# Half-height products gathered, narrow products padded, and the engine orders regrouped in a pipelined vision layer

## The edit

Projections are split in two functions, the whole-height products and the half-height remainders. The remainders of the query-key, output and value projections now stand together behind the whole-height products of all three, and the branch scores (f1, also half height) follow them. Output and last projection each use one PSUM bank (W1) in place of two, and values use W0. The bias product (3 rows) and the maxima product of the branches (9 rows) are given zeros up to 128 rows. The turn of the normalised tokens (a1) moves to bank Z, the transpose of the maxima (bt) to bank X. The last projection (f4) runs ahead of the three value rounds, which stand together. The orders of TensorE, ScalarE, VectorE, GpSimd and of SyncE's copies are regrouped.

```diff
 BANK_USERS = {
     "X": [("b1", B, "maxn", 2), ("b2", B, "maxn", 4), ("b3", B, "maxn", 6), ("b4", B, "maxn", 8),
-          ("e1", DE, "fmaxn", 4)],
-    "Y": [("c1", C, "cexp", 2), ("f1", F, "fexp", 2), ("c2", C, "cexp", 4), ("c3", C, "cexp", 6),
+          ("bt", B, "mT_ready", 1), ("e1", DE, "fmaxn", 4)],
+    "Y": [("c1", C, "cexp", 2), ("c2", C, "cexp", 4), ("f1", F, "fexp", 2), ("c3", C, "cexp", 6),
           ("c4", C, "cexp", 8)],
-    "Z": [("a2", A, "qk_sum", 1), ("d2", DE, "fz_read", 1), ("p", C, "y_read", 2)],
-    "W0": [("y1", DE, "yn_ready", 1), ("a1", A, "xnT_ready", 1), ("cp", DE, "h2_ready", 1), ("v", A, "v_ready", 1),
-           ("d1", DE, "xn2T_ready", 1), ("vg", DE, "gl_ready", 1), ("f4", F, "res_ready", 1)],
-    "W1": [("y1", DE, "yn_ready", 1), ("y2", DE, "ynT_ready", 1), ("e2", F, "fmT_ready", 1),
-           ("cp", DE, "h2_ready", 1), ("v", A, "v_ready", 1), ("f2", F, "comb_ready", 1), ("f3", F, "combT_ready", 1),
-           ("bt", B, "mT_ready", 1), ("f4", F, "res_ready", 1)],
+    "Z": [("a1", A, "xnT_ready", 1), ("a2", A, "qk_sum", 1), ("d2", DE, "fz_read", 1), ("p", C, "y_read", 2)],
+    "W0": [("y1", DE, "yn_ready", 1), ("e2", F, "fmT_ready", 1), ("v", A, "v_ready", 1), ("d1", DE, "xn2T_ready", 1),
+           ("vg", DE, "gl_ready", 1)],
+    "W1": [("y1", DE, "yn_ready", 1), ("y2", DE, "ynT_ready", 1), ("cp", DE, "h2_ready", 1), ("f2", F, "comb_ready", 1),
+           ("f3", F, "combT_ready", 1), ("f4", F, "res_ready", 1)],
...
-        W16 = W[:, 1, :].bitcast(BF16)
+        W16 = W[:, 0, :].bitcast(BF16)
+        X16 = X[:, 0, :].bitcast(BF16)
...
-        sel16 = sb("sel16", [9, E, TB], BF16)
+        sel16 = sb("sel16", [128, E, TB], BF16)
...
-        ones16 = sb("ones16", [PARTS, TB], BF16)
-        fvgb16 = sb("fvgb16", [PARTS, D + GATE], BF16)
+        ones16 = sb("ones16", [128, TB], BF16)
+        fvgb16 = sb("fvgb16", [128, D + GATE], BF16)
+        fmT = sb("fmT", [128, 2, T], BF16)
...
                         stacks(st, 1, "qk_mid")
-                    if st.active(DE):
-                        crossings(st)
-                    if st.active(A):
                         stacks(st, 2, "qk_lo")
                     if st.active(B):
                         maxima(st)
+                    if st.active(DE):
+                        crossings(st)
                     if st.active(F):
...
                         causal_c(st, 0)
-                    if full[F]:
-                        causal(st, F, fprobs, "fexp", "fmasked")
-                    if full[DE]:
-                        deviation_second(st)
                     if full[NEXT]:
                         deviation_first(st)
                     if full[C]:
                         causal_c(st, 1)
                     if full[DE]:
-                        bias_last(st)
+                        deviation_second(st)
+                    if full[F]:
+                        causal(st, F, fprobs, "fexp", "fmasked")
+                    if full[A]:
+                        lows(st)
                     if full[C]:
                         causal_c(st, 2)
-                    if full[A]:
-                        lows(st)
                     if full[B]:
                         split_b(st)
                     if full[C]:
                         causal_c(st, 3)
+                    if full[DE]:
+                        bias_last(st)
...
-                def two_blocks(xT, w, done):
-
-                    for b, rows in enumerate((LOW, HIGH)):
-                        whole_part(W[0:TB, b, 0:D], rows, block_rows(xT, b), w, True)
-                    for b, rows in enumerate((LOW, HIGH)):
-                        side_part(W[0:TB, b, 0:D], rows, block_rows(xT, b), w).then_inc(sem[done], 1)
+                def blocks(bank, width):
+                    return [W[0:TB, bank, b * width:(b + 1) * width] for b in range(2)]
+
+                def blocks_whole(bank, rows, xT, w, width):
+
+                    for b, to in enumerate(blocks(bank, width)):
+                        whole_part(to, rows, block_rows(xT, b), w, b == 0)
+
+                def block_side(bank, rows, xT, w, width, b, done):
+                    side_part(blocks(bank, width)[b], rows, block_rows(xT, b), w).then_inc(sem[done], 1)
...
-                def f4(st):
-                    st.wait_bank(pe, sem, "W0", "f4")
+                def f4_whole(st):
                     st.wait_bank(pe, sem, "W1", "f4")
                     wait_ready(pe, st, "combT_ready", F)
-                    two_blocks(combT, wp, "fin_ps")
+                    blocks_whole(1, LOW, combT, wp, D)
+
+                def f4_side(b):
+                    block_side(1, LOW, combT, wp, D, b, "fin_ps")
...
-                    st.wait_bank(pe, sem, "W1", "bt")
+                    st.wait_bank(pe, sem, "X", "bt")
                     wait_ready(pe, st, "m_parts", B)
                     for b in range(2):
-                        mm = nc.tensor.transpose(W16[0:2 * PARTS * HEADS, b * TB:(b + 1) * TB], mpad[:, b, :],
+                        mm = nc.tensor.transpose(X16[0:2 * PARTS * HEADS, b * TB:(b + 1) * TB], mpad[:, b, :],
                                                  ident16[0:TB, 0:TB])
...
-                def cp(st):
-                    st.wait_bank(pe, sem, "W0", "cp")
+                def cp_whole(st):
                     st.wait_bank(pe, sem, "W1", "cp")
                     wait_ready(pe, st, "ynT_ready", DE)
-                    two_blocks(ynT, wproj, "proj_ps")
+                    blocks_whole(1, LOW, ynT, wproj, D)
+
+                def cp_side(b):
+                    block_side(1, LOW, ynT, wproj, D, b, "proj_ps")
 
                 def a1(st):
-                    st.wait_bank(pe, sem, "W0", "a1")
+                    st.wait_bank(pe, sem, "Z", "a1")
                     wait_ready(pe, st, "xn_ready", A)
-                    turned(W[:, 0, :], xn).then_inc(sem["xnT_ps"], 1)
-
-                def a2(st):
+                    turned(Z[:, 0, :], xn).then_inc(sem["xnT_ps"], 1)
+
+                QK_SIDES = (LOW, LOW, HIGH, HIGH)
+
+                def qk_part(part, c, *start):
+                    return part(Z[0:DH, c // 2, c % 2 * T:(c % 2 + 1) * T], QK_SIDES[c],
+                                [wqk[k][:, c * DH:(c + 1) * DH] for k in range(2)], [xnT[:, k, :] for k in range(2)],
+                                *start)
+
+                def qk_whole(st):
                     st.wait_bank(pe, sem, "Z", "a2")
                     wait_ready(pe, st, "xnT_ready", A)
-                    to = [Z[0:DH, c // 2, c % 2 * T:(c % 2 + 1) * T] for c in range(4)]
-                    weights = [[wqk[k][:, c * DH:(c + 1) * DH] for k in range(2)] for c in range(4)]
-                    x = [xnT[:, k, :] for k in range(2)]
-                    sides = (LOW, LOW, HIGH, HIGH)
                     for c in range(4):
-                        whole_part(to[c], sides[c], weights[c], x, c % 2 == 0)
-                    for c in (0, 2, 1, 3):
-                        mm = side_part(to[c], sides[c], weights[c], x)
-                        if c % 2 == 1:
-                            mm.then_inc(sem["qk_ps"], 1)
+                        qk_part(whole_part, c, c % 2 == 0)
+
+                def qk_sides():
+
+                    for c in (0, 2):
+                        qk_part(side_part, c)
+                    for c in (1, 3):
+                        qk_part(side_part, c).then_inc(sem["qk_ps"], 1)
+
+                def v_whole(st):
                     st.wait_bank(pe, sem, "W0", "v")
-                    st.wait_bank(pe, sem, "W1", "v")
-                    two_blocks(xnT, wv, "v_ps")
+                    blocks_whole(0, HIGH, xnT, wv, D)
+
+                def v_side(b):
+                    block_side(0, HIGH, xnT, wv, D, b, "v_ps")
 
                 def d1(st):
                     st.wait_bank(pe, sem, "W0", "d1")
                     wait_ready(pe, st, "xn2_ready", DE)
                     turned(W[:, 0, :], xn2).then_inc(sem["xn2T_ps"], 1)
 
-                def d2(st):
+                F_SIDES = (LOW, LOW, HIGH)
+
+                def fqk_part(part, c, *start):
+                    flat_z = Z[:, :, :].rearrange("p a n -> p (a n)")
+                    return part(flat_z[:, c * SPACE:c * SPACE + T], F_SIDES[c],
+                                [fqk[k][:, c * MAIN:(c + 1) * MAIN] for k in range(2)],
+                                [xn2T[:, k, :] for k in range(2)], *start)
+
+                def d2_whole(st):
                     st.wait_bank(pe, sem, "Z", "d2")
                     wait_ready(pe, st, "xn2T_ready", DE)
-                    flat_z = Z[:, :, :].rearrange("p a n -> p (a n)")
-                    to = [flat_z[:, c * SPACE:c * SPACE + T] for c in range(3)]
-                    weights = [[fqk[k][:, c * MAIN:(c + 1) * MAIN] for k in range(2)] for c in range(3)]
-                    x = [xn2T[:, k, :] for k in range(2)]
-                    sides = (LOW, LOW, HIGH)
```

(188 more changed lines are left out.)

3 lines of the change are left out of this document (1 added, 2 removed).

## What the kernel has to compute

```python
h = tok(x) @ W + b                              # 64 x 196 tokens of 192
h = h + attn(layernorm(h))                      # 12 heads of 16, causal, relative term
h = h + ffn(layernorm(h))                       # below

def ffn(x):                                     # three attention branches, gated
    gate = softmax(relu(x @ Wg1 + bg1) @ Wg2 + bg2)
    w_e  = softmax of the two largest gates, placed back on the 3 branches
    q, k = split(x @ Wqk + bqk)                 # 3 branches of 64
    v_e  = x @ Wv[e] + bv[e]
    q_0  = depthwise convolution of q_0 along the tokens
    y_e  = causal softmax(q_e k_e^T / 8) @ v_e
    return concat(y_e * w_e) @ Wp + bp
```

## Baseline

| | us |
|---|---|
| median of 3 runs | 2053.0 (2045.84 to 2064.68) |
| profiled execution | 2052.46 |
| its span | 2050.6 |
| TensorE busy in it | 1809.1 (88%) |
| VectorE busy | 1296.5 (63%) |
| GpSimd busy | 875.8 (43%) |
| ScalarE busy | 859.8 (42%) |
| mean granted TensorE clock | 0.929 of full |

### Its profile

How to read it: one execution, slowest core, us unless ns; L and a number is a source line. 1 busy time by engine, 2 the same in 40 slices (tenths; PEclk the granted TensorE clock), 3 DMA queues, 4 the chain that set the end, 5 groups by cost and what they waited for, 6 DMA issues and landing times.

```text
span 2050.6 us, 50204 instructions
## 1 busy us (share of the span) xinstructions
PE 1809.1 (88%) x16884; PEld 1463.1 (71%) x16884; DVE 1296.5 (63%) x3943; ACT 859.8 (42%) x1985; POOL 875.8 (43%) x2315
## 2 busy tenths in 40 slices
PE   7999479999898989898989999898999898999986
PEld 7999367777676767776767777677777677777765
DVE  7211347767676767676667667566767676677653
ACT  0000135545454545454545545445544454455441
POOL 1000145545454545454455545445544454455441
PEclk9999679999998999999999989899999999999995
DMA  8777121112122212122222112221212222221110
GB/s 295 249 248 264 44 62 48 54 52 56 49 57 57 57 44 58 45 57 56 57 57 54 51 39 57 57 57 45 57 47 55 55 57 57 57 55 50 41 28 11
DMA packets 159356, 148.42 MB, mean 72 GB/s; under 512 B 30096, under 2 KB 154000, under 8 KB 154768
## 3 DMA queue, kind: packets, MB, share of 16 engines
q1 hardware_dynamic: 144976, 135.62, 22.7%
q10 hardware_dynamic: 14144, 9.64, 1.5%
HBM read 64.00 MB, written 19.27 MB: 41 GB/s over the span
## 4 chain that ended last, share of the span: by engine, by line
PE 56%; DVE 12%; POOL 8%; issue 8%; ACT 2%; SPq 1%; POOLq 0%; DMA 0%; DVEq 0%; ACTq 0%
PE Z L791 15%; PE W L791 14%; PE X L791 12%; PE Y L791 7%; PE W L860 5%; POOL parts L697 3%; DVE qkrest L1287 3%; DVE mxb L1263 3%; DVE fmx L1325 2%; DVE mx L1270 2%; ACT parts L1086 2%; PE W L934 1%; POOL mpad L725 1%; SPq L613 1%; PE W L787 1%
## 5 line engine op out<-in xcount | busy, mean ns | idle before, releaser
L1103 ACT ACTIVATE probs<-Y 98x490 f32<-98x490 f32 (+1 forms) x512 | 247.7, 540 | 261.1 <-PE Y L791 261.1
L1263 DVE TENSOR_REDUCE mxb<-X 98x5 f32<-98x490 f32 (+1 forms) x512 | 291.1, 609 | 49.7 <-PE X L791 36.7
L663 POOL TENSOR_TENSOR rstd<-vare,mhalf 98x2 f32<-98x2 f32 x128 | 89.2, 697 | 421.3 <-DVE vare L1246 421.3
L682 POOL TENSOR_SCALAR_AFFINE_SELECT probs<-probs 98x294 f32<-98x294 f32 x512 | 216.2, 445 | 0.0
L679 POOL TENSOR_TENSOR hold<-mhalf 98x1 f32<-98x1 f32 x320 | 81.8, 256 | 272.4 <-ACT fprobs L1095 161.7
L791 PE MATMUL X<-maskn,ident 98*98 98x294 bf16 (+2 forms) x704 | 147.5, 301 | 50.2 <-DVE fmx L1325 25.3
L747 POOL TENSOR_TENSOR fnegative<-nought,fmx 98x6 f32<-98x6 f32 x64 | 13.1, 205 | 393.3 <-DVE fmx L1325 393.3
L791 PE MATMUL Z<-xnT,tables 128*96 128x196 f32 (+1 forms) x1024 | 159.2, 350 | 0.6 <-ACT xnT L1086 0.6
L1325 DVE TENSOR_REDUCE fmx<-X 98x2 f32<-98x392 f32 (+3 forms) x256 | 81.1, 379 | 117.5 <-PE X L791 93.5
L791 PE MATMUL Y<-qstack,kstack 99*98 99x196 bf16 (+1 forms) x1536 | 151.4, 236 | 0.4 <-ACT probs L1103 0.4
L791 PE MATMUL Z<-probs,vaug 98*32 98x196 f32 (+1 forms) x3072 | 149.2, 338 | 0.8 <-ACT fk L1089 0.8
(11 more groups left out here) (151 smaller groups left out, 4157.0 us busy)
## 6 DMA issues: line engine op xcount, KB each, us to landing
qstack<-parts SPq DMA_DIRECT2D x384, 73.5 KB, 2.7
kstack<-parts SPq DMA_DIRECT2D x384, 73.5 KB, 2.7
xts<-xt SPq DMA_DIRECT2D x24, 1152.0 KB, 5.4
ha<-h_tokens SPq DMA_DIRECT2D x64, 147.0 KB
hr<-h_tokens SPq DMA_DIRECT2D x64, 147.0 KB
out<-res SPq DMA_DIRECT2D x64, 147.0 KB
h_tokens<-hos ACTq DMA_DIRECT2D x96, 96.0 KB, 3.7
xts<-xe SPq DMA_DIRECT2D x8, 1152.0 KB, 5.6
```

Source lines behind the costliest of these rows:

```text
L663: o.mark(nc.gpsimd.tensor_tensor(r[:, :], var[:, :], mhalf[:, :], ALU.pow))
L682: nc.gpsimd.affine_select(out=own_blocks, in_=own_blocks, compare_op=ALU.is_ge, fill=0.0, base=0, pattern=[[0, E], [1, TB]], channel_multi ...
L1103: nc.scalar.activation(probs[:, g, bank, 0:USED[bank]], Y[0:TB, bank, 0:USED[bank]], ACT.Exp).then_inc(sem["cexp"], 1)
L1263: nc.vector.tensor_reduce(mxb[:, g, 5 * bank:5 * bank + blocks], X[0:TB, bank, 0:blocks * TB].rearrange("p (n j) -> p n j", n=blocks), AX_ ...
```

## Forecast, written ahead of the run

TensorE was taken to bound the kernel, busy 1458.8 of 1620 us of the image loop at clock 0.94. Terms: -85 - 15 - 20 + 60 - 20 = -80 us, giving 1973 us, range 1885 to 2050.

## Timing with the edit

Run time went up by 0.7%.

| | before | after |
|---|---|---|
| median of 26 runs, us | 2063.1 (2042.8 to 2080.9) | 2074.7 (2059.4 to 2096.0) |
| ratio, 95% interval | | 1.007 [1.0045, 1.0095] |
| profiled execution, span in us | 2050.6 | 2085.3 |
| its granted clock | 0.929 | 0.902 |
| granted clock, median of 33 and 28 executions | 0.924 | 0.905 |

The change made the kernel 0.7% slower; 1973 us had been forecast, and the result lies above the range of 1885 to 2050 us, on the other side of no change. The last row of the table is used throughout. Within one kernel, executions differ in time and in granted clock, but the product of the two hardly moves: for the changed kernel 1872 to 1882 us over executions of 2059 to 2096 us, for the kernel before 1894 to 1915. So the product stands for what the program asks of TensorE (work and waits, as if at full clock), and what is left is the clock.

The account below looks back on a forecast made before the run.

Parts of the forecast that it names:

- The transpose of the maxima would no longer wait for GpSimd, -85 us.: TensorE's wait for GpSimd's split maxima, 98.7 us in 63 waits: some 2 us more TensorE work ahead covers most, -85 us.
- The turn of the normalised tokens would fill the wait for the branch maxima, -15 us.: TensorE's 25.3 us wait for the maxima of the branch scores, now filled by that turn: about -15 us.
- Gathering would save about 0.3 us per image net of the last projection's loss.: Projections: two whole/half-height switches fewer per image at 0.30 us, last projection's remainders +0.33 us; net -20 us.
- New waits would give back about 60 us, from the crossing copies and the second norm.: Crossing copies behind the rows of maxima, about 1 us per image; second norm about 0.4; up to +90 us, +60 likely.
- Fewer idle stretches would hold the clock, -20 us.: TensorE's clock: at 0.94, about 12% of time at half clock; a fifth of its cost saved, -20 us.

## Review

### Why the prediction was wrong

The prediction took most of one long wait out, added a few small ones, and expected the clock to hold better with less idle time. It said 1973 us; the kernel took 2074.7 us where it had taken 2063.1.

The main cause of the loss is TensorE's granted clock. Its median fell from 0.924 to 0.905 of full speed, 2% of some 2060 us or about 42 us, against about 26 us that the new order saves (span times granted clock, 1903 us before and 1877 after). With eight idle products of about 0.18 us put into two short waits of each image, and nothing else changed, the same kernel took 2008.4 us at a clock of 0.946, 2.8% less than the kernel before, although span times clock had risen to 1900 us. That half-height or narrow work standing together pulls the clock down by itself is ruled out by the same run, which leaves this work as it is; whether it has a share in the fall was not measured, as the idle products also add whole-height work close behind it.

Where the clock was lost, the traces show for one execution of each kernel. Between 280 and 1900 us TensorE was at half clock for 181 us before and for 304 us after the change. Before, 126 us of it stood behind the wait for GpSimd and 55 behind the backward jumps of the loop; after, 154 behind the two new waits, for the branch exponentials and the second norm, 109 behind the jumps and 41 behind late copies between the branches. With the idle products 133 us were left, 119 of them behind the jumps.

Point by point:

- *The transpose of the maxima would no longer wait for GpSimd, -85 us.* Right: 98.7 us became 9.8.
- *The turn of the normalised tokens would fill the wait for the branch maxima, -15 us.* Right: 25.3 us became 12.1.
- *Gathering would save about 0.3 us per image net of the last projection's loss.* Right, and somewhat more. The three projections took 1251.81 - 1246.83 = 4.98 us in a step before; after it, their parts (1.41 + 0.69 + 0.79 whole, 1.39 half) take 4.28. The last projection went from 1.32 to 1.61 us: 0.41 us saved in all.
- *New waits would give back about 60 us, from the crossing copies and the second norm.* Mis-sized, and one was missed. The second norm's wait was foreseen at 0.4 us per image and is 0.66 (42.4 us in all). The crossing copies (the copies of query and key parts between branches), foreseen at 1 us per image, cost 13.2 us. That these two come to 55.6 us, near the 60, is luck. The branch exponentials were not seen at all: the branch scores now stand one score group ahead of the group that needs their bank, and TensorE waits 48.4 us for ScalarE there. With these exponentials moved ahead on ScalarE, 21 us of this wait went and 22 us came back at the score maxima; the kernel took 2083.7 us.
- *Nothing was said of the code.* At each of 12 turns of the image loop TensorE waits for its instructions, 39.4 us before. After the change it waits twice at each turn, 71.6 us in all, and 12 more blocks of code are fetched; what fits is that the loop's first instructions now lie across the end of a block. With 32 more instructions ahead of the loop the second gap was gone, 44.8 us, but the kernel took 2122.8 us, as the crossing copies were then late in 38 images in place of 8. The Trainium skill says in "Runtime: NRT & Kernel Launch", section "Instruction fetch mechanics", that code streams in by 16 KiB blocks over a DMA queue and that a jump out of the window stalls for a fetch; the trace agrees, with 16.4 KB per packet and 12 packets more.
- *Fewer idle stretches would hold the clock, -20 us.* This is the step that failed, and it had the wrong sign. Its premise failed first: between 280 and 1900 us TensorE idled for 161 us before and for 186 after, as the wait for the exponentials and the second gap at the turn had come on top. What it made of the premise failed too. With the loop shifted and the crossing copies ahead of the row of maxima, TensorE idled less than in the kernel before (213.0 us of the whole span, 241.5 before), and the clock was 0.903 against 0.929. The wait before was one of about 1.6 us per image, and the clock fell behind it 28 times between 280 and 1900 us, in some images and not in others. The waits after are two: 0.63 us and then, some 1.4 us of work later, 0.30 us in 39 images, and up to 1.3 and 1.2 us in the first images and in those behind a backward jump. The clock fell behind 16 of the 17 waits of 1.2 us, and in 6 of the 39 images behind the short pair. In the kernel with the loop shifted and the crossing copies ahead, such a short pair was followed by 6.8 us at 0.50 (1.2 of 2.4 GHz), with no other wait over 0.2 us in the 9 us ahead of it. So the total of the waits did not tell the clock. The Trainium skill tells in "TensorE: Matmul & The Clock Gate", section "A second HAM failure mode: psum-queue depth-cycling", that idle moments between groups of products, each of them short, can make the clock swing between its two levels. The trace agrees, at 0.63 and 0.30 us.

So there is a gain in the new order, bound up with three things that the forecast did not look at. With the loop shifted by 32 instructions, the crossing copies issued ahead of the row of maxima, and the two short waits filled, the new order took 1920.9 us, 7.1% less than the kernel before. Without the fill it took 2049.5 us, no different from before, at a clock of 0.897. The kernel before was given no idle products, so how much of the 7.1% is the order's was not measured; by span times clock it is 55 us (1903 to 1848).

What stays open: why the same two short waits let the clock fall in some steps and not in the next, and why the place of the loop in the program moves the clock: the kernel before, with its loop 228 instructions further on and otherwise unchanged, lost 2.5%, nearly all by the clock (0.924 to 0.904, span times clock 1903 to 1906 us). In its trace the half-clock time between 280 and 1900 us is 290 us in place of 181, and 92 of the 109 more stand behind the backward jumps. How much of the changed kernel's fall from 0.924 to 0.905 is owed to the place of its loop, and how much to the new waits, was not separated. The second gap at the turn is not needed for it: with one gap and the crossing copies ahead the clock stayed at 0.897, and with both gaps and the two waits filled it rose to 0.946.

### What to carry to other kernels

Where a trace shows TensorE at two clock levels, work out span times granted clock beside the time: it tells what a change of order did, where the time alone mixes it with the clock. A wait of a few tenths of a microsecond that comes back in every step can cost several microseconds at half clock; look at what stands ahead of each fall, cover it with work, and if none is to hand, idle products can pay (here they added 23 us to span times clock, and the time fell by 66 us). And after any edit of a long loop, compare the code packets and the gaps at the backward jump: the place of the loop in the program can move the time by more than the edit.

### What was not expected of the hardware

- Span times granted clock stayed within 0.6% for the changed kernel (1872 to 1882 us over 28 executions) while its time ranged over 1.8%.
- With one block of TensorE's code on the way, 16 KB on one DMA engine for about a microsecond, a 24.5 KB copy between SBUF places took 3.2 us in place of 1.8. In the kernel with the shifted loop 34 of the 65 such copies that met a block took over 2.5 us, and none of the 47 that met none; this came with 58.9 us of waits in 38 images.
- Eight products per image that nobody reads, about 0.18 us each, made the program 66 us quicker.
